# Expert outputs added by indirect DMA into a token table in DRAM, instead of stored by expert slot and gathered by token

**Profiler page.** How to read it: one execution, slowest core, us unless ns; L and a number is a source line. 1 busy time by engine, 2 the same in 40 slices (tenths; PEclk the granted TensorE clock), 3 DMA queues, 4 the chain that set the end, 5 groups by cost and what they waited for, 6 DMA issues and landing times. The chain is left out here.

```text
span 1865.4 us, 26210 instructions
## 1 busy us (share of the span) xinstructions
PE 1432.6 (77%) x9168; PEld 1102.4 (59%) x9168; DVE 1314.6 (70%) x2439; ACT 682.4 (37%) x1341; POOL 552.0 (30%) x603
## 2 busy tenths in 40 slices
PE   6713889988899889999899876777777637999910
PEld 5512667766677667767677664555555426777710
DVE  4878899988989988899798834565656443545434
ACT  0012553455434553345534431322222214655500
POOL 1830123322233222332232213425354330000065
PEclk9856999999999989999999987988888858999965
DMA  5410000000000010000100003000000022342223
GB/s 183 152 63 11 13 1 18 7 30 24 1 18 7 16 37 1 1 24 7 34 1 1 1 1 147 1 1 20 8 20 6 27 71 100 124 146 76 84 65 100
DMA packets 31663, 76.73 MB, mean 41 GB/s; under 512 B 6328, under 2 KB 19000, under 8 KB 27832
## 3 DMA queue, kind: packets, MB, share of 16 engines
q1 hardware_dynamic: 27960, 65.77, 10.0%
q0 software_dynamic: 3584, 9.44, 1.7%
HBM read 58.68 MB, written 16.52 MB: 40 GB/s over the span
## 5 line engine op out<-in xcount | busy, mean ns | idle before, releaser
L744 PE MATMUL rw_ps_tok<-rw_Wcv,rw_kf 128*128 128x256 f32 (+1 forms) x1536 | 255.2, 345 | 0.0
L768 PE MATMUL rw_ps_mat<-rw_xk,rw_Wcks 128*128 128x288 f16 x1536 | 213.8, 300 | 49.7 <-ACT rw_relu L892 28.2
L744 PEld LDWEIGHTS rw_ps_tok<-rw_Wcv,rw_kf 128*128 128x128 f32 (+1 forms) x1536 | 220.9, 172 | 34.0 <-issue 8.3
L768 PEld LDWEIGHTS rw_ps_mat<-rw_xk,rw_Wcks 128*128 128x128 f16 x1536 | 151.9, 102 | 109.3 <-ACT rw_relu L892 37.4
L709 PE MATMUL rw_ps_mat<-rw_xa,rw_Wa 128*128 128x288 f32 x768 | 202.2, 422 | 4.6 <-DVE rw_xa L1051 4.6
L642 POOL TENSOR_SCALAR rw_tr<-rw_tr 128x512 f32<-128x512 f32 (+1 forms) x48 | 74.1, 1555 | 431.4 <-ACT rw_tr L904 431.1
L709 PEld LDWEIGHTS rw_ps_mat<-rw_xa,rw_Wa 128*128 128x128 f32 x768 | 148.3, 196 | 48.3 <-issue 7.3
L1132 DVE RECIPROCAL rw_BB<-rw_PP 128x1152 f32<-128x1152 f32 x16 | 117.5, 7342 | 0.0
L912 ACT ACTIVATE rw_kv<-rw_ps_tok 128x256 f32<-128x256 f32 (+1 forms) x96 | 33.3, 346 | 221.6 <-PE rw_ps_tok L744 221.4
L2231 PE MATMUL ep_ps_y<-ep_W2s,ep_hids 128*128 128x256 f16 (+1 forms) x960 | 108.3, 273 | 6.8 <-ACT ep_hids L2271 4.5
L744 PE MATMUL rw_ps_tok<-rw_Wo,rw_ys 128*128 128x256 f32 (+1 forms) x384 | 80.2, 374 | 42.5 <-DVE rw_ys L1139 28.9
(11 more groups left out here) (209 smaller groups left out, 2785.8 us busy)
## 6 DMA issues: line engine op xcount, KB each, us to landing
ep_W<-in_W SPq DMA_DIRECT2D x16, 1024.0 KB, 6.6
tok_pT<-in_patchesT SPq DMA_DIRECT2D x4, 1728.0 KB, 11.6
tok_pR<-in_patches SPq DMA_DIRECT2D x4, 1536.0 KB, 15.5
exp_in<-at_zeros SPq DMA_DIRECT2D x4, 1152.0 KB, 8.2
rw_Wck<-in_Wck SPq DMA_DIRECT2D x16, 256.0 KB, 2.6
rw_Wcv<-in_Wcv SPq DMA_DIRECT2D x4, 1024.0 KB, 5.6
ep_xr<-exp_in SPq DMA_DIRECT2D x8, 512.0 KB, 4.0
exp_out<-ep_y SPq DMA_DIRECT2D x8, 512.0 KB, 3.1
```

Of the source, the lines that this page charges most:

```text
L744: a = nc.tensor.matmul(ps_tok[rows, bank, 0:of.stop - of.start], x[:, m, first:first + r], w[:, m, of], start=(m == 0), stop=(m == depth - 1))
L768: a = nc.tensor.matmul(ps_mat[:, 2 * (m % 2) + h, 0:HALF], Wcks[:, w, b * FF + m * P:b * FF + (m + 1) * P], xk[:, x, b, h * HALF:(h + 1) * ...
```

**Old kernel.**

| | before |
|---|---|
| time, median of 3 (lowest to highest) | 1871.28 us (1869.26 to 1874.52) |
| profiled execution, its own time / its span | 1867.24 / 1865.4 us |
| granted TensorE clock, mean share of full speed | 0.899 |
| busy: PE / VectorE / ScalarE / GpSimd | 77% / 70% / 37% / 30% |
| DMA, mean over the span | 41 GB/s, 76.73 MB |
| chain that ended last: GpSimd gathers L1996 | 3% of the span |

**Task.**

```python
gates = softmax(flat @ Wgate)                       # N x 8
_, top_inds = top_k(gates, 2)
mask = zeros((N, E), bool).at[arange(N)[:, None], top_inds].set(True)
pos = cumsum(mask, axis=0) * mask - 1
keep = (pos < capacity) & mask                      # capacity = ceil(2 N / 8) = 576
p_eff = where(kp, p, capacity)
exp_in = zeros((E, capacity, d)).at[e_flat, p_eff].set(flat[t_flat], mode='drop')
hmid = gelu(einsum('ecd,edf->ecf', exp_in, W1) + b1)
exp_out = einsum('ecf,efd->ecd', hmid, W2) + b2
gate = gates[t_flat, e_flat] * kp
p_g = minimum(p_eff, capacity - 1)
moe = zeros((N, d)).at[t_flat].add(exp_out[e_flat, p_g] * gate[:, None])
x = x + moe                                         # end of the block
h = layernorm(h + x)                                # the kernel's output; h is the block's input
```

**Patch.** Each H2 row carries four more columns into `exp_in` (the token's two gates, its first expert, its number plus one), so a row is 260 elements wide. At the start of the expert stage VectorE makes X + H0 and SyncE stores it to a new DRAM table `total` of N rows and 640 spare rows. For every expert VectorE reads the four columns of the expert's rows, picks the gate and the row of `total`, and multiplies each output tile by its gate after the bias; GpSimd adds the tile to `total` by an indirect DMA with an add, five for an expert, and waits until an expert's five have landed before the next expert's. Empty slots go to the spare rows. After the last expert SyncE loads `total` in four plain chunks; VectorE takes the statistics, GpSimd makes root and shift, ScalarE and VectorE scale, and SyncE stores. The experts' block and the final block are one. At the start of attention SyncE clears the semaphores of the RWKV stage, so that they can be used again. The arrays `gate` and `src_i` and the table `exp_out` are gone.

```diff
+XD = D + 4
...
 
-        exp_in = nc.dram_tensor("exp_in", (2 * N + 2 * CHUNKS * NT * P, D), F32, kind="Internal").ap()
-        exp_out = nc.dram_tensor("exp_out", (2 * N, D), F32, kind="Internal").ap()
+        exp_in = nc.dram_tensor("exp_in", (2 * N + 2 * CHUNKS * NT * P, XD), F32, kind="Internal").ap()
+        total = nc.dram_tensor("total", (N + NT * P, D), F32, kind="Internal").ap()
         used = tokenizer(nc, t, X, H0, ident, half_neg)
-        rwkv(nc, t, X, H0, ident, half_neg, used)
-        gate = sb("gate", [P, 2, CHUNKS * NT])
-        src_i = sb("src_i", [P, 2, CHUNKS * NT], mybir.dt.uint32)
-        H2 = sb("H2", [P, NT, D])
+        used = rwkv(nc, t, X, H0, ident, half_neg, used)
+        H2 = sb("H2", [P, NT, XD])
...
-                        here = slice(s[0] * NT, s[0] * NT + NT) if isinstance(s[0], int) else bass.ds(s[0] * NT + s[1] * NT, NT)
-                        V.tensor_tensor(gate[:, :, here], best[:, :, 0:2].rearrange("p n k -> p k n"), keep[:], ALU.mult
-                                        ).then_inc(kept, 1)
                         then(V.tensor_tensor(dst[:], slot[:], spare[:], ALU.subtract),
-                             V.tensor_tensor(src[:], slot[:], keep[:], ALU.mult))
+                             V.tensor_copy(H2[:, :, D:D + 2], best[:, :, 0:2]),
+                             V.tensor_copy(H2[:, :, D + 2:D + 3], who[:, :, 0:1]),
+                             V.tensor_copy(H2[:, :, D + 3:XD], token[:].rearrange("p (n a) -> p n a", a=1)))
                         then(V.tensor_tensor(dst[:], dst[:], keep[:], ALU.mult))
                         then(V.tensor_tensor(dst[:], dst[:], spare[:], ALU.add))
                         dve.sem_inc(carrier, 1)
-                        V.tensor_copy(src_i[:, :, here], src[:]).then_inc(kept, 1)
                         then(V.tensor_copy(dst_i[:], dst[:]))
                         V.tensor_scalar(spare[:], spare[:], float(NT * P), None, ALU.add).then_inc(kept, 1)
+                        V.tensor_scalar(token[:], token[:], float(CT), None, ALU.add).then_inc(kept, 1)
...
-                        nc.vector.tensor_tensor(H2[0:r, i, :], xn2[0:r, i, :], row[0:r, 0, :], ALU.mult
+                        nc.vector.tensor_tensor(H2[0:r, i, 0:D], xn2[0:r, i, :], row[0:r, 0, :], ALU.mult
                                                 ).then_inc(h2_scaled.sem, 1)
                     for i, (_, r) in enumerate(TILES):
                         wait(h2_scaled, s, i + 1)
-                        nc.vector.tensor_tensor(H2[0:r, i, :], H2[0:r, i, :], row[0:r, 1, :], ALU.add).then_inc(kept, 1)
+                        nc.vector.tensor_tensor(H2[0:r, i, 0:D], H2[0:r, i, 0:D], row[0:r, 1, :], ALU.add).then_inc(kept, 1)
...
-def experts(nc, t, X, H0, gate, src_i, scatter, scattered, exp_in, exp_out, out, half_neg):
+def experts(nc, t, X, H0, scatter, scattered, exp_in, total, out, half_neg):
...
+        xr = sb("xr", [P, TURN, NT, XD])
...
+        shift = sb("shift", [P, TT])
+        expert = sb("expert", [P, 1])
+        dummy = sb("dummy", [P, NT])
+        empty = sb("empty", [P, NT])
+        first_of = sb("first_of", [P, NT])
+        gates = sb("gates", [P, 2, NT])
+        gate = sb("gate", [P, TURN, NT])
+        row_f = sb("row_f", [P, NT])
+        row_i = sb("row_i", [P, TURN, NT], mybir.dt.uint32)
...
+                def chunk_tiles(c):
+                    whole, part = slice(c * CT, c * CT + 4 * P), slice(c * CT + 4 * P, (c + 1) * CT)
+                    return ((lambda rows: rows[whole, :].rearrange("(i p) d -> p i d", p=P), S[:, c * NT:c * NT + 4, :]),
+                            (lambda rows: rows[part, :], S[0:CT - 4 * P, c * NT + 4, :]))
+                nc.sync.dma_start(dummy[:], t["dummy"]).then_inc(dummy_in, 16)
                 for c in range(TURN):
-                    sp.sem_inc(y_stored[c], 32)
                     load_weights(c, c)
                     if c == 0:
                         sp.wait_ge(scattered, 16 * 2 * NT * CHUNKS)
                     load_rows(c, c)
+                for c in range(CHUNKS):
+                    sp.wait_ge(base_made, (c + 1) * NT)
+                    for rows, tiles in chunk_tiles(c):
+                        nc.sync.dma_start(rows(total), tiles).then_inc(base_stored, 16)
+                nc.sync.dma_start(total[N:N + 4 * P, :].rearrange("(i p) d -> p i d", p=P), S[:, 0:4, :]).then_inc(base_stored, 16)
+                nc.sync.dma_start(total[N + 4 * P:N + CT, :], S[0:CT - 4 * P, 4, :]).then_inc(base_stored, 16)
                 with nc.sync.Fori(0, E // TURN - 1) as n:
                     for c in range(TURN):
-                        store(c, (n, c), n * TURN + c)
+                        wait(y_out, (n, c))
                         load_rows(c, n * TURN + (TURN + c))
                         load_weights(c, n * TURN + (TURN + c))
-                for c in range(TURN):
-                    store(c, (E // TURN - 1, c), E - TURN + c)
-                for c in range(TURN):
-                    sp.wait_ge(y_stored[c], 32 + 32 * E // TURN)
+                sp.wait_ge(added, 16 * NT * E)
+                for c in range(CHUNKS):
+                    for rows, tiles in chunk_tiles(c):
+                        nc.sync.dma_start(tiles, rows(total)).then_inc(total_in[c], 16)
+                for c in range(CHUNKS):
+                    sp.wait_ge(normed[0], 3 * (c + 1))
+                    sp.wait_ge(normed[1], 2 * (c + 1))
+                    for rows, tiles in chunk_tiles(c):
+                        nc.sync.dma_start(rows(out), tiles).then_inc(stored, 16)
+                sp.wait_ge(stored, 32 * CHUNKS)
...
+                credit(pool, landed)
+                pool.wait_ge(base_stored, BASE)
+                for e in range(E):
+                    s = e // TURN, e % TURN
+                    for i, (_, r) in enumerate(TILES):
+                        pool.wait_ge(y_out.sem, y_out.at(s, i + 1))
+                        nc.gpsimd.indirect_dma_start(out=total, out_offset=bass.IndirectOffsetOnAxis(
+                                                         ap=row_i[0:r, s[1], i:i + 1], axis=0),
+                                                     in_=y[0:r, s[1], i, :], in_offset=None, compute_op=ALU.add
+                                                     ).then_inc(added, 16)
+                    pool.wait_ge(added, 16 * NT * (e + 1))
+                    pool.sem_inc(landed.sem, 1)
+                for c in range(CHUNKS):
+                    part = slice(c * NT, (c + 1) * NT)
+                    pool.wait_ge(mv_made, c + 1)
+                    nc.gpsimd.tensor_scalar(vr[:, part], mv[:, part, 1], 1.0, EPS, ALU.mult, ALU.add).then_inc(ve, 1)
+                    pool.wait_ge(ve, c + 1)
+                    nc.gpsimd.tensor_tensor(rs[:, part], vr[:, part], half_neg[:, 0:NT], ALU.pow).then_inc(rs_made, 1)
+                    pool.wait_ge(rs_made, c + 1)
+                    nc.gpsimd.tensor_tensor(shift[:, part], mv[:, part, 0], rs[:, part], ALU.mult).then_inc(back, 1)
+                    pool.wait_ge(back, c + 1)
+                    nc.gpsimd.tensor_scalar(shift[:, part], shift[:, part], -1.0, None, ALU.mult).then_inc(shift_made, 1)
...
+                for c in range(CHUNKS):
+                    act.wait_ge(shift_made, c + 1)
+                    for i in (0, 2, 4):
+                        r, at = TILES[i][1], c * NT + i
+                        nc.scalar.activation(S[0:r, at, :], S[0:r, at, :], ACT.Identity, bias=shift[0:r, at:at + 1],
+                                             scale=rs[0:r, at:at + 1]).then_inc(normed[0], 1)
...
+                    nc.vector.tensor_tensor(y[0:r, c, i, :], ps_y[0:r, i % 2, 0:D], b2[0:r, c, :], ALU.add).then_inc(y_plus.sem, 1)
+                    wait(y_plus, s, i + 1)
+                    nc.vector.tensor_scalar(y[0:r, c, i, :], y[0:r, c, i, :], gate[0:r, c, i:i + 1], None, ALU.mult
+                                            ).then_inc(y_out.sem, 1)
+                def destinations(s):
+                    V, c = nc.vector, s[1]
+                    at = lambda k: xr[:, c, :, D + k]
+                    V.tensor_scalar(expert[:], expert[:], 1.0, None, ALU.add).then_inc(chosen.sem, 1)
+                    dve.wait_ge(x_in[c], loads(s))
+                    dve.sem_inc(carrier, 1)
+                    V.tensor_scalar(empty[:], at(3), 0.5, None, ALU.is_lt).then_inc(chosen.sem, 1)
+                    wait(chosen, s, 2)
+                    V.tensor_scalar(first_of[:], at(2), expert[:, 0:1], None, ALU.is_equal).then_inc(chosen.sem, 1)
+                    V.tensor_tensor(empty[:], empty[:], dummy[:], ALU.mult).then_inc(chosen.sem, 1)
+                    wait(chosen, s, 4)
+                    V.tensor_tensor(gates[:, 0, :], first_of[:], at(0), ALU.mult).then_inc(chosen.sem, 1)
+                    V.scalar_tensor_tensor(out=gates[:, 1, :], in0=first_of[:], scalar=1.0, in1=at(1), op0=ALU.subtract,
```

(135 more changed lines are left out.)

**Outcome.** The edit saved 3.1% of the run time.

| | before | after |
|---|---|---|
| time, median of 4 (lowest to highest) | 1870.37 us (1869.26 to 1874.52) | 1812.49 us (1810.54 to 1813.19) |
| span of the profiled execution | 1865.4 us | 1809.9 us |
| from the end of the last output tile's bias to the end | 85.8 us | 25.8 us |

The ratio is 0.9686, 95% interval 0.9671 to 0.9702: 58 us less. The 40 slices of the page after, each now 45.2 us: the last slice holds the end of the last expert and the whole final stage, and POOL (GpSimd) works through the experts at 2 to 3 tenths, where it had stood idle.

A forecast was written before the change was run, and what follows sets the result against it. GpSimd's forty serial gathers were taken to set the end: a new final stage of 29 us against 85.8 saves 57, the expert stage gives back 4, so 53 less gives 1818, shaded to 1816 us, range 1805 to 1832.

The forecast's parts named there:

- GpSimd's gathers: After the last output tile: forty gathers issued one after another set the end, in a tail of 85.8 us.
- VectorE's second pass over the tile: New final stage, after the last tile: a second VectorE pass, estimated at 0.4 us.
- the last add with its landing: New final stage: one scatter-add issue of about 1.2 us, then a landing estimated at 4 us.
- loads up to the first chunk: New final stage: 0.5 us of issue, then 4.0 us for the first table chunk.
- four chunks on VectorE: New final stage: four chunks of statistics and half of the scaling on VectorE, 3 us each.
- root and shift: New final stage: roots and shift on GpSimd, estimated at 2.2 us.
- scaling on ScalarE: New final stage: scaling on ScalarE, estimated at 1.1 us.
- store: End of the new final stage: store issue 1 us, landing 3 us.
- X + H0 adds and the first expert's routing: Expert stage, ahead of VectorE's first subtraction, where it idled 6.25 us: costs about 2 us.
- nine small VectorE operations: Each later expert: 1.6 to 2 us of operations where VectorE idled 2.72 us; 2 us for all.
- The rival: Expert stage: five adds take 38 us against the expert's 28, experts stall, run takes 1890 us; chance of slower 0.04.
- the shading: Whole forecast: lowered from 1818 to 1816 us because the first chunk's statistics run while later chunks land.

**Why the prediction was right, and which of its terms were mis-sized.**

The main cause, shown: in the kernel before, after the last expert, GpSimd issued forty indirect gathers one after another, 65 us from the first (1784.08) to the end of the last (1849.03), with no matmuls left to hide them. After the change it issues forty indirect adds, of which thirty-nine lie within the experts, where GpSimd had been idle and TensorE set the pace; one is left behind the last tile. With all forty adds put behind the last tile and the rest of the change kept, the kernel took 1895.65 us, slower than the 1870 before. So neither the table nor the plain loads made the gain by themselves; the place of the indirect DMAs did.

- The prediction named GpSimd's gathers as what sets the end. Right: with rows of half the bytes in the kernel before, the time was the same (ratio 0.9997, interval 0.9978 to 1.0016) and a gather's issue stayed at 0.95 us, so it is issue and not transfer that was removed.
- It summed the new final stage, after the last expert's last tile, to 29 us (its terms add up to 29.4); it took 25.8, from the last tile's bias at 1784.06 to 1809.9. Term by term, forecast and measured: VectorE's second pass over the tile (the multiplication by the gate) 0.4 and 0.4; the last add with its landing 5.2 and 3.45; loads up to the first chunk 4.5 and 4.5; four chunks on VectorE 12 and 9.9; root and shift 2.2 and 2.3; scaling on ScalarE 1.1 and 1.6; store 4 and 3.7. Two terms carry the error.
- The add was mis-sized by 1.75 us. The 2.8 us of a gather, from which it was estimated, runs from the start of its issue (the first chunk's last gather starts at 1800.12 and releases VectorE at 1802.70), so adding 1.2 of issue to a landing of 4 counted the issue twice, and the supplement for reading the target was too large: from the start of its issue to the loads the add took 3.17 us, and a plain write in its place 2.32.
- VectorE's chunks were mis-sized by 2.1 us: a chunk takes 2.7 us, and the scaling of the last chunk lies behind the root, not in this term.
- It expected that the X + H0 adds and the first expert's routing, which stand ahead of VectorE's first subtraction, cost 2 us. The subtraction did come 1.8 us later (11.96 us after the first transposes in place of 10.18), but the experts lost less: to its last bias the first one took 36.15 us in place of 35.12, 1.0 more.
- It allowed another 2 us for nine small VectorE operations in each of the seven later experts. These experts took 0.6 us more in all (199.33 in place of 198.71), and VectorE's idle time where the small operations went shrank from 2.72 to 0.98 us and was not used up. The 0.6 comes with a cost that the prediction put at nothing, the second pass inside the experts: TensorE's weight loads waited for it seven times, 1.5 us in all, where before they never waited for VectorE, and the six experts from the second to the seventh took 0.10 us longer each. In the code TensorE's wait for a free output tile in PSUM counts the second pass, though the bias has by then read the tile. No run took that wait away, so its price is read from the trace alone.
- The rival, adds so slow that the experts stall, fell: an expert's five adds with their landing take 11.1 us even back to back, in 28 us of matmuls, plain writes in their place left the time the same (1811.09 us, interval of the ratio overlapping), and the seventh expert took 28.07 us with its adds, 28.08 with writes and 28.07 with all adds moved behind the last expert.
- The forecast was shaded down by 2 us because the first chunk's statistics run while later chunks land. They did, but the sum held the load of the first chunk alone, so this saving was in it already; that the shading brought the forecast nearer is luck.
- Together: the final stage was 3.2 us shorter than its 29, and the expert stage gave back 2.4 less than the 4 us forecast (1.65), against the 2 us of shading; 1816 us lay 3.5 above the 1812.49 measured.

**What to carry to other kernels.**

Work that an idle engine issues in series costs its full length where it follows the last product, and next to nothing where each piece can start as its operand appears and the engine has the time: look in the slices for an engine that idles through one stage and is alone in the next. Price a series of indirect DMAs by the count of issues, not by bytes: here 1.25 us from one gather to the next at either row size. Where a landing time comes from a row, see whether it starts at the issue's start or end before another issue is added to it.

**What the runs showed of the hardware.**

An indirect add to DRAM costs GpSimd 1.56 us of issue for 128 rows of 1 KB, a plain indirect write 0.96, a gather 0.95, and brings more packets (7040 on the queue with forty adds, 3584 with forty writes, attention's scatters in both); from issue to release the last 64-row add took 3.17 us and the write 2.32. The Trainium skill, "DMA: Bandwidth & Descriptors", section "Anatomy of one DMA — SWDGE (gpsimd) path", puts a fixed cost of about 2.0 us on a DMA issued from GpSimd; the write lies near it, with 2.32 measured.

Four of the forty gathers of before took far longer than 0.95 us. The timeline of that stretch, with what VectorE did at two of them:

```profile
1785.41 5.68 POOL L1996 DMA_INDIRECT ex_got<-exp_out,src_i  x1 [0.30 <-issue]
...
1818.45 4.03 DVE L2029 SCALAR_TENSOR_TENSOR ex_S<-ex_got,gate,ex_S 128x256 f32<-128x256 f32 x10
...
1819.39 3.93 POOL L1996 DMA_INDIRECT ex_got<-exp_out,src_i  x1 [0.30 <-issue]
```

The first ends at 1791.09, 0.82 us behind VectorE's X + H0 adds, which run from 1783.48 to 1790.27; the one from 1819.39 ends at 1823.32, 0.84 behind VectorE's weighting, which ends at 1822.48. The other two (2.46 and 3.93 us) end 0.83 and 0.82 behind such a stretch; the four cost about 12 us of the 65. With all adds behind the last expert, where VectorE was idle, no issue of forty was longer than 1.67 us; the same adds among the experts, beside VectorE's work, took up to 2.47. The Trainium skill, "SBUF — State Buffer", section "SBUF: two separate sides", says that VectorE and GpSimd share a pair of SBUF ports as an exclusive lock, and that a VectorE operation with two SBUF inputs and a GpSimd operation that reads SBUF block each other for a whole instruction. Both stretches here are of operations with two SBUF inputs, and a gather takes its row numbers from SBUF, so the long issues may be such a wait. That is not shown: other gathers beside the same stretches took 0.95 us, with half rows the gather that had taken 2.46 us took 1.23 and ended 0.35 ahead of its stretch, and no run took one of the stretches away from the gathers.
